# Expert tiles of a GNN and mixture kernel: carried rows, results scattered by token, plain float32 projections

### What does this kernel compute?

```python
def conv(x, a, eps, W, b):
    ax = a @ x
    h = ax + (1.0 + eps[0]) * ax
    for i in range(3):
        h = relu(h @ W[i].T + b[i])
    return h

def graph(x1, x2, G, ...):
    return concatenate((conv(x1, G, ...), conv(x2, G, ...)), axis=1) @ Wm.T + bm

def mixture(x, Wg, bg, W1, b1, W2, b2):
    scores = x @ Wg.T + bg
    topk_scores, topk_idx = top_k(scores, 2)
    combine = sum(softmax(topk_scores)[..., None] * one_hot(topk_idx, 8), axis=-2)
    out = 0
    for e in range(8):
        h = relu(x @ W1[e].T + b1[e])
        out = out + combine[..., e:e + 1] * (h @ W2[e].T + b2[e])
    return out

x = x + graph(layernorm(x), x2, adj, ...)
x = x + mixture(layernorm(x), ...)
```

### What was edited?

- Each expert has one region of slots for all blocks. The first group is 17 tiles, all full (256 rows of one expert out of blocks 0 to 5); rows that fill no whole tile are carried to the second group of 22. That makes 39 tiles; spare ones read rows prepared as empty.
- A slot row has 130 elements: the 128 values, the row of the result (an integer), and the token's share for that expert.
- VectorE multiplies a result by that share when it takes it from PSUM, and GpSimd scatters it by the carried row number, two indirect DMAs per tile. The end reads whole blocks of results by plain loads and adds two of them to the kept rows; blocks 0 to 5 are added while later tiles run.
- The up-projection is four plain float32 matmuls on the loaded weights; the splits of weights and rows are gone. A tile's rows are turned back between the two halves of a later tile's up-projection, into another PSUM bank.
- No tile but the first transposes runs inside block 7's turns; the 17 tiles run beside its chain. The rings are 6 deep for rows and 4 for results (4 and 2 before).

```diff
-GROUP_BLOCKS = (6, 2)
-TILES = tuple((TOP * c // TS + E - 1 + 1) // 2 * 2 for c in CAP)
-ALL_TILES = sum(TILES)
+CLOSED = 6
+REGION = N + TS
+ROW = D + 2
+FULL_TILES = TOP * CLOSED * NB // TS - (E - 1)
+SETTLED_TILES = TOP * CLOSED * NB // TS + (E - 1)
+ALL_TILES = TOP * N // TS + (E - 1)
+XR = 6
+YR = 4
...
+            def load_rows(i):
+                g = group(i)
+                k = i - FIRST_TILE[g]
+                at = sp.value_load(tab[g][0:1, 0, k:k + 1], min_val=0, max_val=EMPTY_ROW + SPARE * TS - TS)
+                if i >= XR:
+                    sp.wait_ge(t_stored[(i - XR) % YR], 16 * TA * used(i - XR, YR))
+                sp.dma_start(xr[:, i % XR, :, :], tile_rows(slot_rows[bass.ds(at, TS), :])).then_inc(rows_in[i % XR], 16)
...
+            def load_sums(b):
+                for i in range(TOP):
+                    r = i * N + b * NB
+                    sp.dma_start(yin[:, b, i, :], result_rows[r:r + NB, :].rearrange("(p j) d -> p (j d)", j=JT))\
+                        .then_inc(y_in[b], 16)
...
+            for b in range(CLOSED):
+                store_out(b)
+            stored_by(sp, ALL_TILES)
+            for b in range(CLOSED, BLOCKS):
+                load_sums(b)
+            for b in range(CLOSED, BLOCKS):
+                store_out(b)
...
-            nc.gpsimd.memset(zero[:, :], 0.0).then_inc(const_step, 1)
+            nc.gpsimd.memset(empty[:, :, :, :], 0.0).then_inc(const_step, 1)
...
+            def make_rows(j):
+
+                pool.wait_ge(ln_done, BLOCKS + j + 1)
+                wait(pool, scattered, 16 * TOP * JT * j)
+                wait(pool, rows_made, 4 * j)
+                nc.gpsimd.tensor_copy(rowsrc[1][:, :, 0:D], rowsrc[0][:, :, 0:D]).then_inc(rows_made, 1)
+                for i in range(TOP):
+                    nc.gpsimd.tensor_copy(rowsrc[i][:, :, AT_ROW:AT_ROW + 1].bitcast(I32),
+                                          goal[:, i, :].rearrange("p (j o) -> p j o", o=1)).then_inc(rows_made, 1)
...
+            def give_back(i):
+
+                pool.wait_ge(t_out, i + 1)
+                for a in range(TA):
+                    pool.indirect_dma_start(
+                        out=result_rows[:, :], in_=tyr[:, i % YR, a * D:a * D + D], in_offset=None,
+                        out_offset=bass.IndirectOffsetOnAxis(
+                            ap=xr[:, i % XR, a, AT_ROW:AT_ROW + 1].bitcast(U32), axis=0)).then_inc(t_stored[i % YR], 16)
...
+            for _, _, stages, i in plan(BLOCKS):
+                if i >= 2:
+                    give_back(i - 2)
+                if "normT" in stages:
+                    make_rows(BLOCKS - 1)
+                if "rank" in stages:
+                    scatter(BLOCKS - 1)
+            for i in range(FULL_TILES, ALL_TILES + 2):
+                give_back(i - 2)
...
-                        last = three(upP[pair][:, half * TS:half * TS + TS],
-                                     wsplit[:, slot % 2, 0, c * P:c * P + P],
-                                     wsplit[:, slot % 2, 1, c * P:c * P + P],
-                                     tTh[:, slot % 2, :], tTl[:, slot % 2, :], True, True)
...
+                    last = pe.matmul(upP[pair][:, half * TS:half * TS + TS], wbuf[:, i % WR, c * P:c * P + P],
+                                     tT[:, i % 2, :], start=True, stop=True)
...
+            def tiles(i):
+                if i + 1 < ALL_TILES:
+                    turn_tile(i + 1)
+                if 0 <= i < ALL_TILES:
+                    up_pair(i, 0)
+                if i >= 2:
+                    return_tile(i - 2)
+                if 0 <= i < ALL_TILES:
+                    up_pair(i, 1)
+                if 1 <= i <= ALL_TILES:
+                    down_tile(i - 1)
...
+            def returned_tile(i):
+                if i >= YR:
+                    dve.wait_ge(t_stored[i % YR], 16 * TA * used(i - YR, YR))
+                dve.wait_ge(t_rows, i + 1)
+                for a in range(TA):
+                    last = nc.vector.tensor_scalar(tyr[:, i % YR, a * D:a * D + D], back[:, a * D:a * D + D],
+                                                   xr[:, i % XR, a, AT_PROB:AT_PROB + 1], None, ALU.mult)
+                last.then_inc(t_out, 1)
```

More of the change, by code:

```diff
@@ L52 @@
 TA = TS // P
-GROUP_BLOCKS = (6, 2)
-CAP = tuple(n * NB for n in GROUP_BLOCKS)
-STRIDE = tuple(c + TS for c in CAP)
-TILES = tuple((TOP * c // TS + E - 1 + 1) // 2 * 2 for c in CAP)
-FIRST_TILE = (0, TILES[0])
-ALL_TILES = sum(TILES)
+MT = N // TS
+CLOSED = 6
+REGION = N + TS
+EMPTY_ROW = E * REGION
+SPARE = E - 1
+ROW = D + 2
+AT_ROW, AT_PROB = D, D + 1
+FULL_TILES = TOP * CLOSED * NB // TS - (E - 1)
+SETTLED_TILES = TOP * CLOSED * NB // TS + (E - 1)
+ALL_TILES = TOP * N // TS + (E - 1)
+GROUP_TILES = (FULL_TILES, ALL_TILES - FULL_TILES)
+FIRST_TILE = (0, FULL_TILES)
+STRIDE = (4680, 1)
+TILES = (TOP * MT + E + SPARE, 1)
+SEG = 2 * E
 WR = 4
+XR = 6
+YR = 4
 WS = 2 * HID
@@ L77 @@
          15: ["norm_b"], 17: ["normT"], 19: ["gates"], 21: ["top_a"], 22: ["top_b"], 24: ["rank"], 26: ["close"]}
[L78 to L81, removed]
+LAST_CHAIN = {0: ["h0"], 1: ["layer1"], 2: ["layer2"], 3: ["layer3"], 4: ["merge"], 5: ["rows"],
+              6: ["norm_a", "norm_b"], 7: ["normT"], 8: ["gates"], 9: ["top_a"], 10: ["top_b"], 11: ["rank"],
+              12: ["close"]}
+ROWS_AHEAD = KT - 6
+TURN_AHEAD = KT - 2
+KEEP_TURN = 20
+LAST_KEEP_TURN = 8
 SPLIT_W = 26
 X_AHEAD = 6
-POOL_TILES = IN_BODY_7 + 12
 def plan(b):
     if b == BLOCKS:
-        return [(None, [], LAST_CHAIN.get(t, []), IN_BODY_7 + t) for t in range(TILES[0] - IN_BODY_7)]
+        return [(None, [], LAST_CHAIN.get(t, []), t) for t in range(FULL_TILES)]
     turns = []
@@ L95, in plan @@
         split = [t + AHEAD] if t + AHEAD < KT or b < BLOCKS - 1 else []
-        stages = [x for x in CHAIN.get(t, []) if b > 0 and (x != "close" or b == GROUP_BLOCKS[0])]
-        before, after = ((t + u - FIRST_STEP) * IN_BODY_7 // (KT - FIRST_STEP) for u in range(2))
-        turns.append((t, split, stages, before if b == BLOCKS - 1 and before >= 0 and after > before else None))
+        stages = [x for x in CHAIN.get(t, []) if b > 0 and (x != "close" or b == CLOSED)]
+        turns.append((t, split, stages, -1 if b == BLOCKS - 1 and t == TURN_AHEAD else None))
     return turns
@@ L124, in gnn_mixture @@
         ll = sb("ll", [P, 2, NB], F32R)
-        lnr = sb("lnr", [P, NB])
-        KEEP = NB + 2 * TOP * JT
-        keep = sb("keep", [P, KEEP])
+        rowsrc = [sb(f"rowsrc{i}", [P, JT, ROW]) for i in range(TOP)]
+        keep = sb("keep", [P, NB])
         xres = sb("xres", [P, NB])
@@ L163, in gnn_mixture @@
         chosen = sb("chosen", [P, (JT + 1) * E])
-        bases = [sb(f"base{g}", [P, E]) for g in range(2)]
+        bases = sb("bases", [P, E])
         nextslot = sb("nextslot", [P, E])
@@ L196, in gnn_mixture @@
         upP = [ctx.enter_context(nc.psum_tensor(f"up{i}", [P, NB], F32)) for i in range(2)]
+        back = acc[0]
         tin = ctx.enter_context(nc.psum_tensor("tin", [P, NB], F32))
@@ L263, in bodies, with used, stored_by @@
             body(1, 1, plan(1))
-            with eng.Fori(1, GROUP_BLOCKS[0] // 2) as k:
+            with eng.Fori(1, CLOSED // 2) as k:
                 for par in range(2):
                     body(2 * k + par, par, plan(2))
-            for b in range(GROUP_BLOCKS[0], BLOCKS + 1):
+            for b in range(CLOSED, BLOCKS + 1):
                 body(b, b % 2, plan(b))
[L270 to L304, removed]
-        def group(i):
[L308 to L319, removed]
+        def used(i, ring):
+            return i // ring + 1
+        def stored_by(eng, tiles):
+            for k in range(YR):
+                eng.wait_ge(t_stored[k], 16 * TA * ((tiles - k + YR - 1) // YR))
+        def group(i):
+            return 0 if i < FIRST_TILE[1] else 1
         block = ctx.enter_context(nc.Block())
@@ L353, in i_of @@
[L353 to L362, removed]
+                return base.rearrange("(p a) d -> p a d", a=TA)
@@ L364, in group_ready, with empty_behind @@
+            def empty_behind():
+                sp.wait_ge(ends_known, 1)
+                sp.wait_ge(empty_made, 2)
+                for e in range(E):
+                    at = sp.value_load(ends_at[0:1, e:e + 1], min_val=0, max_val=E * REGION - TS)
+                    sp.dma_start(tile_rows(slot_rows[bass.ds(at, TS), :]), empty[:, e, :, :]).then_inc(empty_out, 16)
             def group_ready(g):
                 sp.wait_ge(tables, g + 1)
-                sp.wait_ge(scattered, 16 * TOP * JT * (GROUP_BLOCKS[0] if g == 0 else BLOCKS))
@@ L367, in group_ready @@
[L367 to L372, removed]
-                        group_ready(1)
-                    load_rows(i + 2, (slot + 2) % WR, group(i + 2))
-                    load_weights(i + 2, (slot + 2) % WR, group(i + 2))
-                if not isinstance(i, int) or i >= 2:
-                    store_rows(i - 2, (slot - 2) % WR, group(i - 2))
```

(196 more changed lines are left out.)

334 lines of the change are left out of this document (130 added, 204 removed).

### What does the profiler show before the change?

One profiled execution on the slowest core, in us unless ns is written; L12 is line 12 of the kernel. 1 busy time (PEld: TensorE's weight loads), 2 busy tenths in 40 slices (PEclk: granted clock), 3 DMA queues, 4 the chain that ended last, 5 costly groups with the idle time before them and its releaser, 6 DMA issues.

```text
span 706.3 us, 10830 instructions
## 1 busy us (share of the span) xinstructions
PE 622.2 (88%) x3112; PEld 509.7 (72%) x3112; DVE 384.7 (54%) x1087; ACT 418.1 (59%) x835; POOL 198.2 (28%) x210
## 2 busy tenths in 40 slices
PE   4676899999999899999999998999989988899830
PEld 3444687887887787887887787888877877777720
DVE  6888757557557466666656764533122552322462
ACT  3333665565566465575475476766687776777610
POOL 2233200400400400220300352214433253177755
PEclk9999999999999999999999999999999999999975
DMA  7554444744654635555554378553556468677542
GB/s 268 179 179 150 164 149 151 234 153 149 228 160 150 195 135 178 181 177 169 190 177 155 134 249 295 185 199 129 165 181 219 154 221 265 191 230 237 185 146 71
DMA packets 50913, 129.37 MB, mean 183 GB/s; under 512 B 7728, under 2 KB 20016, under 8 KB 50864
## 3 DMA queue, kind: packets, MB, share of 16 engines
q1 hardware_dynamic: 45360, 116.16, 49.7%
q0 software_dynamic: 5504, 12.66, 5.5%
HBM read 111.94 MB, written 16.84 MB: 182 GB/s over the span
## 4 chain that ended last, share of the span: by engine, by line
PE 69%; DVE 12%; issue 7%; ACT 5%; POOL 3%; DMA 2%; POOLq 1%; SPq 0%; DVEq 0%; ACTq 0%
PE ty L640 12%; PE up L546 8%; PE up L547 8%; PE up L548 8%; PE acc L546 7%; PE acc L548 7%; PE acc L547 7%; DVE Al L809 4%; PE lay L546 2%; PE lay L548 2%; PE ty L647 2%; PE lay L547 2%; POOL gathered L496 2%; ACT tyT L767 2%; DVE stats L820 2%
## 5 line engine op out<-in xcount | busy, mean ns | idle before, releaser
L809 DVE TENSOR_TENSOR Al<-raw,Ah 128x512 fp32r<-128x512 f32 x256 | 182.2, 731 | 92.9 <-ACT Ah L677 91.4
L677 ACT ACTIVATE Ah<-raw 128x512 fp32r<-128x512 f32 x256 | 156.6, 630 | 79.9 <-PE up L548 40.1
L471 POOL DMA_INDIRECT slots<-lnr,slots x64 | 65.4, 1021 | 300.6 <-DVE slots L939 236.4
L546 PE MATMUL up<-Ah,Xh 128*128 128x512 f32 x256 | 105.5, 412 | 28.9 <-DVE Al L809 17.7
L546 PE MATMUL acc<-Ah,Xh 128*128 128x512 f32 x256 | 103.1, 403 | 0.0
L547 PE MATMUL up<-Al,Xh 128*128 128x512 f32 x256 | 101.3, 396 | 0.0
L548 PE MATMUL up<-Ah,Xl 128*128 128x512 f32 x256 | 101.3, 396 | 0.0
L548 PE MATMUL acc<-Ah,Xl 128*128 128x512 f32 x256 | 100.0, 391 | 0.0
L547 PE MATMUL acc<-Al,Xh 128*128 128x512 f32 x256 | 99.8, 390 | 0.0
L640 PE MATMUL ty<-th,wbuf 128*128 128x256 f32 x384 | 91.6, 381 | 7.7 <-ACT tyr L762 7.5
L546 PEld LDWEIGHTS up<-Ah,Xh 128*128 128x128 f32 x256 | 49.0, 192 | 49.3 <-DVE Al L809 23.2
(11 more groups left out here) (144 smaller groups left out, 942.8 us busy)
## 6 DMA issues: line engine op xcount, KB each, us to landing
raw<-adj_l SPq DMA_DIRECT2D x128, 512.0 KB, 3.4
wbuf<-wraw SPq DMA_DIRECT2D x48, 516.0 KB, 4.0
xr<-slots SPq DMA_DIRECT2D x48, 128.0 KB, 2.5
results<-tyr SPq DMA_DIRECT2D x48, 128.0 KB
keepd<-keep SPq DMA_DIRECT2D x8, 264.0 KB, 4.3
kept<-keepd POOLq DMA_DIRECT2D x8, 264.0 KB, 3.5
th<-x_rows SPq DMA_DIRECT2D x8, 256.0 KB, 2.7
rawx<-x_rows SPq DMA_DIRECT2D x8, 256.0 KB, 3.1
```

The lines of the kernel that those rows point to most:

```text
L471: pool.indirect_dma_start(out=xs[g][:, :], in_=lnr[:, at:at + D], in_offset=None, out_offset=bass.IndirectOffsetOnAxis(ap=slots[:, p:p + 1 ...
L546: pe.matmul(ps, wh, ih, start=start, stop=False)
L677: return nc.scalar.activation(dst, src, ACT.Copy)
L809: return nc.vector.tensor_tensor(dst, src, f(hi), ALU.subtract)
```

### How fast was the old version?

| | |
|---|---|
| time, median of 3 runs | 706.14 us (705.9 to 706.73) |
| the profiled execution's own time | 709.2 us |
| its span | 706.3 us, granted clock 0.98 |
| TensorE matmul busy | 622.2 us (88%) |
| ScalarE busy | 418.1 us (59%) |
| VectorE busy | 384.7 us (54%) |
| GpSimd busy | 198.2 us (28%) |
| DMA | 129.37 MB, mean 183 GB/s |
| chain of work that ended last | PE 69%, DVE 12%, issue 7%, ACT 5%, POOL 3%, DMA 2% |

### Did it help?

Run time went down by 5.3%.

| | before | after |
|---|---|---|
| time, median | 706.02 us (703.97 to 706.73, 4 runs) | 668.59 us (667.55 to 669.15, 4 runs) |
| ratio, 95% interval | | 0.9473 (0.945 to 0.9496) |
| span of the profiled execution | 706.3 us | 666.6 us |
| block 7's turns begin (last graph matmul of block 6) | 408.5 us | 414.7 us |
| block 7's turns end | 502.1 us | 469.6 us |

The page after the change: the busy time, share and instructions of each engine, then TensorE in 40 slices, the clock granted to it in tenths, the DMA engines' share, and the chain.

The account below looks back on a forecast made before the run. The prediction took TensorE and the waits between tiles to set the pace where the change acts. From 706 us it took 35 for tiles and 14 for the end and added 5, giving 662; it predicted 661 us, between 648 and 677.

Parts of the forecast that it names:

- TensorE sets the pace of a tile: Expert tiles: TensorE's own work, two projections of 1.72 us and transposes of 0.45 us, gives 3.89 us per tile after.
- Plain float32 costs 0.2 us a tile: Up-projection: plain float32 in place of twelve split matmuls raises TensorE's work from about 3.69 to 3.89 us a tile.
- The new order hides ScalarE's copy of a result: Before a tile's rows are turned back: half an up-projection in between removes TensorE's 0.41 us idle, leaving the bare 3.89 us.
- The end is 14 us shorter: After the last tile: scatters, plain loads, additions and store replace sixteen gathers, about 14 us for 28.
- 5 us for the start and the change of tables: Added cost of 5 us: larger memset at the start, and a wait for the second table, needed by tile 17.
- 35 from tiles: All tiles: 187 us before (32 at 3.69 us, 16 at 4.32 us), 152 us after (39 at 3.89 us), 35 us less.
- The rival, scatters that set the pace: GpSimd's two scatters per tile at 2.72 us make tiles 6.0 us: 83 us more, about 745 us; chance of slower 0.06.

### Why was the prediction right?

The forecast was 661 us, 648 to 677 (its sum gave 662); measured were 668.59 us, 37.4 us less than before. The main cause is the number of tiles: the kernel after the change with nine empty tiles added, 48 in all, takes 704.83 us, 36.2 us more than with 39. All other parts of the change nearly cancel.

- **TensorE sets the pace of a tile.** Right. The forecast time from tile to tile was 3.89 us: two float32 projections of 1.72 us and four transposes, with no wait. The trace after the change shows 3.89 us over long stretches, and nine more tiles cost 4.0 us each.
- **Plain float32 costs 0.2 us a tile.** Right. Put alone into the kernel before, it made a tile 4.53 us long instead of 4.32 us and the kernel 6.1 us slower by the ratio (1.0086, 1.0067 to 1.0105). Without splits ScalarE, VectorE and GpSimd have less to do, but TensorE was not waiting for that work.
- **The new order hides ScalarE's copy of a result.** Right, and this is what pays for the float32. With only the transposes put back ahead of the up-projection a tile takes 4.52 us, 0.41 us of it waiting for ScalarE, and the kernel 680.07 us, 10.5 us more by the ratios.
- **The end is 14 us shorter.** Right: from the last result turned back to the end of the span it is 14.0 us for 28.5 us, as the two traces show; no run had this part alone.
- **5 us for the start and the change of tables.** This term failed; it was too small. No cost of the larger memset is seen (the first matmul starts at 9.94 us for 9.81 us, and at 10.5 us in the kernel before with plain float32 alone, which has the small one), but at the change of tables TensorE waited 5.2 us for the rows of tile 16 and 7.9 us for those of tile 17. I had looked at when the scatters of block 7 end, and not at what stands in order behind them on the queues: tile 10's results behind eight scatters on GpSimd, and eight stores of empty rows ahead of tile 17's load on the one queue of loads. With these stores a turn earlier tile 17's wait was gone and the kernel took 661.21 us, 7.4 us less; tile 16's wait was then 6.2 us.
- **What was left out of the sum.** The graph blocks, which the change does not edit, became 6.2 us slower up to block 7; a pad of 32 bytes ahead of their weights gave 6.9 us back (661.65 us). By stages this is nearly the whole distance between the forecast and the measured time. And two loads of rows came 2.55 us late in all, beside the loads for the early sums.
- **The other side of the errors.** From block 7's turns to the last result turned back, the forecast was 30 us less (35 from tiles, 5 given back), and the traces show 269.3 us before and 237.9 us after, 31.4 us less, although the waits after were larger than forecast. The kernel before also had more to lose: I took its 32 tiles beside the graph layers as free of gaps and 16 as waiting for ScalarE, but TensorE was idle for 8.2 us between 418 and 560 us (2.1 us of 418 to 502.3 us, and 6.1 us of 502.3 to 560 us), and from 560 us on 26 of 27 tiles waited for ScalarE's copy, 11.2 us in all. That the errors on the two sides, of the same sign, cancelled in the difference was luck.
- **The rival, scatters that set the pace**, did not come: the 78 result scatters took 0.98 us each, and GpSimd was idle for 98 us between them, 85 us of it until a result was ready. By the chain, block 7's eight scatters on the same engine did hold up the rows of tile 16.

The measured parts (-36.2 tiles, -14.5 end, +6.1 float32, -10.5 order, +6.9 address, +7.4 stores in the queue) add up to -40.8 us for -37.4 us; they were taken one at a time and share some waits, so they need not add up. The end is read from the traces. The tiles, the address and the stores are differences of medians; by the ratios they are 35.0, 6.5 and 8.0 us. Not run alone were the scattered results in place of stores and gathers, the rings' depth, and the move of twelve tiles out of block 7's turns.

### What carries over to other kernels?

Where one engine is full, count its work per unit and the number of units first; the splits taken off other engines were worth nothing here, and nine units fewer were worth nearly the whole gain. When a stage is fed by tables and by buffers that come free through a chain of DMAs, write down what stands in order on each issuing queue at that moment: one line moved by a turn gave 7.4 us. After a change of tile sizes compare a stage that was not edited, and look at start addresses if its matmuls run at another pace.

### What was not expected of the hardware?

- **A start address 32 bytes off.** Float32r matmuls of 128x512 followed each other every 0.227 us with weights that start at a multiple of 64 bytes in each partition (before the change, and after it with the pad), and every 0.233 us with weights 32 bytes past one, 2.7% slower. Nine matmuls take 2.04 us before the change and 2.10 us after it:

```profile
199.44 0.39 PE L546 MATMUL acc<-Ah,Xh 128*128 128x512 f32 x1
...
201.48 0.39 PE L546 MATMUL acc<-Ah,Xh 128*128 128x512 f32 x1
```

```profile
200.83 0.40 PE L526 MATMUL acc<-Ah,Xh 128*128 128x512 f32 x1
...
202.93 0.40 PE L526 MATMUL acc<-Ah,Xh 128*128 128x512 f32 x1
```

  All seven traces divide this way: the median of these matmuls is 389 ns in the three kernels at a multiple of 64 bytes and 396 ns in the four that are 32 bytes past one. The Trainium skill ("SBUF — State Buffer", Operand start alignment) says of element-aligned addresses that they are legal and that its rule is "about legality, not speed". The runs agree that they are legal, and show that the speed differs; only this one shift was tried.
- **The clock after a short wait.** Ahead of tile 16's first transposes TensorE stood still from about 536.3 to 541.4 us, and then ran at a granted clock of 0.50, the lower of its two levels, 1.2 GHz, before it came back.

```profile
541.47 0.69 PE L597 MATMUL tin<-ident,xr 128*128 128x128 f32 x2 [5.18 <-DMA xr<-slots]
541.95 1.91 PE L607 MATMUL up<-tT,wbuf 128*128 128x256 f32 x4
...
545.22 1.89 PE L616 MATMUL ty<-th,wbuf 128*128 128x256 f32 x8
```

  The windows behind this wait and behind the one for tile 17 (us, busy us of PE, PEld, DVE, ACT, POOL, granted clock, DMA share, GB/s):

```profile
541.40:544.20 2.80, 2.73 (x9) 2.27 (x10) 0.00 (x0) 0.62 (x2) 1.27 (x2) 0.50 0.91 301
...
554.90:558.60 3.70, 3.63 (x12) 3.02 (x13) 0.61 (x2) 1.22 (x3) 0.00 (x0) 0.54 0.88 298
```

  Each of the two waits was followed by about 3 us at a granted clock of 0.50 to 0.54, in which four float32 matmul instructions took 1.91 us instead of 1.03 us. The waits cost more than their idle time: from the first transposes to the down-projection it was 3.75 us here and 3.83 us behind the second wait, for 2.17 us in the clean stretch (603.37 to 605.54 us), so about 1.6 us more each. With the stores moved a wait of 6.2 us was followed by 6.6 us for a whole tile instead of 3.9 us.
- **Sums in the way of rows.** Twelve loads of 256 KB for the early sums were issued from 628 to 639 us; from 633 to 641 us the DMA share was 1.04, and one tile's rows, issued at 635.7 us, took 5.6 us to land, for a median of 2.7 us. The Trainium skill ("DMA: Bandwidth & Descriptors", Queues, rings and completion order) says that each DMA engine takes the descriptors of a queue in order; this trace fits it, as the rows were issued right behind four such loads on one queue, but does not show that the order was the cause: a scatter issued at 630.46 us on GpSimd's queue took 5.08 us to land too, for a median of 2.5 us, so busy DMA engines alone may explain it.
